# A post-norm attention and channel-mix layer on eight cores: the sum of gated value and y computed by VectorE instead of GpSimd

## Chip, cores and metric

The kernel runs on the 8 cores of one Trainium2 chip, each with its own share of the tokens and with no traffic between cores. The metric is the device time in microseconds of the slowest core. Engines are named as in the profile: PE is TensorE, DVE is VectorE, ACT is ScalarE, POOL is GpSimd, SP is SyncE, which here only issues DMAs.

## What is computed

One layer, in float32, over x of shape 16 x 1024 x 512; each core has two sequences of 1024 tokens.

```python
x = layernorm(x + attention(x))
x = layernorm(x + channel_mix(x))

def attention(x):          # 16 heads of 32
    q, k, v = split(x @ Wqkv.T + bqkv)
    q, k = rope(rmsnorm(q, gq)), rope(rmsnorm(k, gk))
    vk  = sum over tokens of [v, 1] (outer) relu(k)
    res = vk applied to relu(q)
    out = res[:-1] / (res[-1] + 1e-6)
    return rmsnorm(out @ Wout.T + bout, gout)

def channel_mix(x):
    xr = mu_r * x + (1 - mu_r) * x_prev      # x_prev: the token before
    xk = mu_k * x + (1 - mu_k) * x_prev
    return sigmoid(xr @ W_r.T) * (square(relu(xk @ W_k.T)) @ W_v.T)
```

## The kernel before

A core has 16 tiles of 128 tokens; a tile is held as 128 x 512 floats. Every matrix product is made of three products of high and low parts (lines 404, 406 and 407, inside the helper `product`), so each operand needs a high part, which ACT rounds, and a low part, which DVE or POOL gets by subtraction. The program of each engine is written out by hand, slot by slot; slots are counted by `s`, and each engine works strictly in its written order, held only by semaphores.

Slots 0 to 15 compute q, k and v of tile `s`, and from slot 9 on also the attention output of tile `s - 9`. From slot 16 (`MIX_START`) the channel mix runs in 8 blocks of two tiles (256 tokens), two slots to a block: the **first slot** of block b and the **second slot**. The attention tail of the later tiles (7 to 15) goes on in these slots up to the first slot of block 4. In the last three blocks only the channel mix is left.

What happens around the change, in the order of a block:

- PE, first slot: the two key products of block b (`key_product`, psum_q; they wait for `d_ml`, DVE's low parts of xk, L1093), the attention product, the receptance product of tile 2b (psum_k; in block order it waits for `p_ml`, POOL's low parts of xr, L1365). Second slot: the value products of both tiles (psum_kv and psum_v) and the second receptance product.
- ACT rounds mixed inputs to their high part (`mixed_high`, L772), squares the key activation (`key_act`, L778 to L783), takes the sigmoid (`gate_of`, L788), and writes y and the output rows (`normalised`, L792).
- DVE: `gated(t)` (L1105) multiplies the value product of tile t by its gate into z. `z_stats(t)` takes the row statistics of z by BATCH_NORM_STATS2 (L1054) and an aggregate (L1056). `mixed` (L1086) makes the mixed inputs of the next block, eight 128 x 256 instructions to a block, `mixed_low` (L1093) and `key_low` (L1098) the low parts, `h_stats` the statistics of the attention residual, `y_transpose` (L1066) the 32 x 32 transposes of y that go through memory (`y_mid`) and come back as yT; it waits until the previous tile's blocks have left. `q_denominator` begins with q_prod (L1018).
- POOL: `z_residual(t)` (L1359) adds y to z between DVE's `gated(t)` and `z_stats(t)`. `residual(n)` (L1319) adds x to the attention output. `inverse_std` and `mean_shift` (L1324, L1327, L1332) work on 128 x 1 columns, `o_rms` (L1310, L1313) likewise; DVE's `o_norm` (L1049) waits for the latter.

The last tile (15) is not touched by the change: DVE already adds y to its two halves itself (`last_stats`, L1122).

Of the kernel before, what the change touches and what calls it, by code (L numbers as in the profile page):

```python
# [25 lines left out]
ALU = mybir.AluOpType  # L26
# [15 lines left out]
def need(eng, sem, count):  # L42

    if count > 0:
        eng.wait_ge(sem, count)
# [6 lines left out]
def postnorm_layer(nc, x, x_T, w_kqv, b_kqv, g_kq, w_out, b_out, g_out, w_ffn, mu_rk,  # L52
# [12 lines left out]
    BT = 2  # L65
# [7 lines left out]
    Y_RING = 10  # L73
# [13 lines left out]
    def sem(name):  # L87
        return ctx.enter_context(nc.semaphore(name))
# [21 lines left out]
    with ctx:  # L110
# [47 lines left out]
        gate, z, z_out = cut([P, 2, D]), cut([P, 2, D]), cut([P, 2, D])  # L158
# [94 lines left out]
        t_u, a_u, a_uh, a_us, d_ul = (sem(n) for n in ("t_u", "a_u", "a_uh", "a_us", "d_ul"))  # L253
        t_r, a_g, t_w, d_z, p_z, d_zr = (sem(n) for n in ("t_r", "a_g", "t_w", "d_z", "p_z", "d_zr"))
        d_zs, d_zm, p_zv, p_zi, p_zh, a_zo, d_zo = (
# [366 lines left out]
        def _(act):  # L622
# [172 lines left out]
            def y_write(n):  # L795
                act.wait_ge(p_sh, n + 1)
                need(act, p_z, n - Y_RING + 1)
                normalised(0, y[:, n % Y_RING, :], h_sum[:, n % 2, :], n, a_yw)
# [155 lines left out]
        def _(dve):  # L954
# [146 lines left out]
            def gated(t):  # L1101
# [3 lines left out]
                nc.vector.tensor_tensor(z[:, t % 2, :], psum_w[t % 2][:, :], gate[:, t % 2, :], ALU.mult).then_inc(d_z, 1)  # L1105

            def z_stats(t):
                dve.wait_ge(p_z, t + 1)
                row_stats(1, z[:, t % 2, :], t, d_zs, d_zm)
# [75 lines left out]
            for s in range(MIX_START, SLOTS):  # L1185
# [25 lines left out]
                elif not second:  # L1211
# [9 lines left out]
                    if m is not None:  # L1221
                        h_stats(m)
                    key_low(b, 1)
                    z_stats(BT * b - 1)
                    if key_mix_ahead(b + 1):
# [4 lines left out]
                else:  # L1230
# [25 lines left out]
                    if b + 1 < BLOCKS:  # L1256
                        for i in range(KC, 2 * KC):
                            mixed(b + 1, i)
                    z_stats(BT * b)

        @block.gpsimd
        def _(pool):
# [93 lines left out]

            def z_residual(t):
                pool.wait_ge(d_z, t + 1)
                nc.gpsimd.tensor_tensor(z[:, t % 2, :], z[:, t % 2, :], y[:, t % Y_RING, :], ALU.add).then_inc(p_z, 1)  # L1359

            def mixed_low(b, i):
# [32 lines left out]
            for s in range(MIX_START, SLOTS):  # L1394
# [16 lines left out]
                elif not second:  # L1411
# [4 lines left out]
                    if b + 1 < BLOCKS:  # L1416
                        token_before(b + 1)
                    z_residual(BT * b - 1)
                    if m is not None:
# [6 lines left out]
                else:  # L1426
# [4 lines left out]
                    if m is not None:  # L1431
                        residual(m)
                        inverse_std(0, m, d_mv, p_ve, p_is)
                        mean_shift(0, m, p_is, p_sh)
                    z_residual(BT * b)
                    if tail_tile(s + 1) is not None:
# [58 lines left out]
```

## Time and profile before

| | us |
|---|---|
| the three runs shown | 383.92, 384.18, 364.2 |
| their median | 383.92 |
| the profiled execution | 364.01 |
| its span, slowest core (core 1) | 362.2 |
| spans of the eight cores | 358.8 to 362.2 |

The time of an execution is the span of its slowest core and some 1.8 us around it. The profile describes one execution; times in the timeline count from the start of the core's span. A matmul row's duration is longer than the step from one matmul to the next, since matmuls are pipelined.

### The profile page before, as it was taken

How to read it: one execution, taken by the hardware profiler on the slowest of the kernel's cores; microseconds unless marked ns; L12 is line 12 of the kernel's file. 1: busy time of each engine (PE TensorE's matmuls, PEld its weight loads, DVE VectorE, ACT ScalarE, POOL GpSimd, SP SyncE). 2: the span in 40 equal slices, each digit the busy share in tenths (PEclk: the TensorE clock that was granted, in tenths of full speed). 3: DMA queues.
4: the chain of work that ended last, by engine and by line, in shares of the span. 5: the costliest groups of instructions: out<-in, count | busy, mean ns of one | idle time of the engine just before them, and what ended most of it. 6: DMA issues, size and time to landing. Idle time of an engine off the chain costs nothing.

```text
span 362.2 us, 6460 instructions; the slowest of 8 cores (358.8 to 362.2 us)
## 1 busy us (share of the span) xinstructions
PE 344.6 (95%) x2167; PEld 282.2 (78%) x2167; DVE 272.4 (75%) x455; ACT 226.3 (62%) x462; POOL 191.7 (53%) x295
## 2 busy tenths in 40 slices
PE   8999999999999999999999999999999997978993
PEld 5787888878677888888687898888887976766983
DVE  3768656555879878986699999999999658475634
ACT  5867566558566565654886585684874965736741
POOL 2037744444336657657663386495593864417352
PEclk9999999999999999999999999999999999999998
DMA  7996101111101231137305142423414414133011
GB/s 178 318 316 177 31 32 30 31 29 60 58 3 58 61 87 31 48 78 213 102 6 110 43 103 88 80 70 96 99 56 118 99 59 80 52 95 65 32 58 58
DMA packets 54947, 30.84 MB, mean 85 GB/s; under 512 B 35585, under 2 KB 44417, under 8 KB 54914
## 3 DMA queue, kind: packets, MB, share of 16 engines
q1 hardware_dynamic: 54914, 30.43, 31.3%
q8 instruction: 17, 0.28, 0.3%
q14 instruction: 16, 0.13, 0.1%
HBM read 22.03 MB, written 8.39 MB: 84 GB/s over the span
## 4 chain that ended last, share of the span: by engine, by line
PE 50%; DVE 20%; POOL 10%; issue 8%; ACT 6%; DMA 4%; SPq 1%; DVEq 0%; POOLq 0%; ACTq 0%
DVE area L1086 6%; PE psum_k L404 5%; PE psum_k L406 5%; PE psum_k L407 5%; PE psum_q L404 4%; PE psum_q L407 4%; PE psum_q L406 4%; PE psum_v L404 4%; PE psum_v L406 4%; PE psum_v L407 4%; POOL wa_lo L1365 3%; DVE q_prod L1018 2%; PE psum_o L404 2%; DMA y_mid<-y_blocks 2%; PE psum_o L407 2%
## 5 line engine op out<-in xcount | busy, mean ns | idle before, releaser
L1267 POOL TENSOR_TENSOR area<-area 128x256 f32<-128x256 f32 x32 | 24.1, 774 | 49.3 <-DVE area L988 49.3
L404 PE MATMUL psum_q<-wa_hi,key_hi 128*128 128x256 f32 x128 | 36.7, 287 | 6.1 <-DVE wa_lo L1093 6.1
L772 ACT ACTIVATE wa_hi<-area 128x512 fp32r<-128x512 f32 x32 | 19.6, 625 | 36.0 <-DVE area L1086 36.0
L404 PE MATMUL psum_v<-wa_hi,area_r 128*128 128x512 f32 (+1 forms) x92 | 36.9, 401 | 0.0
L406 PE MATMUL psum_q<-wa_lo,key_hi 128*128 128x256 f32 x128 | 36.2, 283 | 0.0
L407 PE MATMUL psum_q<-wa_hi,key_lo 128*128 128x256 f32 x128 | 36.2, 283 | 0.0
L406 PE MATMUL psum_v<-wa_lo,area_r 128*128 128x512 f32 (+1 forms) x92 | 35.5, 386 | 0.0
L407 PE MATMUL psum_v<-wa_hi,area_r 128*128 128x512 f32 (+1 forms) x92 | 35.4, 385 | 0.0
L1086 DVE SCALAR_TENSOR_TENSOR area<-area,mu 128x256 f32<-128x256 f32 x64 | 34.0, 586 | 0.0
L1324 POOL TENSOR_SCALAR var_eps<-mean_var 128x1 f32<-128x1 f32 x32 | 11.0, 342 | 42.9 <-DVE mean_var L1056 40.1
L1359 POOL TENSOR_TENSOR area<-area,y 128x512 f32<-128x512 f32 x15 | 20.9, 1396 | 23.1 <-DVE area L1105 23.1
L1267 POOL TENSOR_TENSOR q_ring<-area 128x256 f32<-128x256 f32 x32 | 23.9, 766 | 14.1 <-DVE area L988 14.1
L404 PEld LDWEIGHTS psum_q<-wa_hi,key_hi 128*128 128x128 f32 x128 | 24.5, 191 | 7.6 <-issue 7.5
L1319 POOL TENSOR_TENSOR h_sum<-h_sum,x_res 128x512 f32<-128x512 f32 x16 | 22.4, 1403 | 10.7 <-DVE h_sum L1049 10.7
L1098 DVE TENSOR_TENSOR area_r<-area,area_r 128x512 fp32r<-128x512 f32 x16 | 18.8, 1176 | 11.9 <-ACT area L783 11.9
L404 PE MATMUL psum_k<-wa_hi 128*128 128x512 f32 x64 | 25.3, 396 | 2.4 <-POOL wa_lo L1365 2.4
L760 ACT ACTIVATE area<-area,mu_rest 128x256 f32<-128x256 f32 x56 | 24.5, 499 | 3.8 <-DMA area<-y_mid 3.8
L404 PE MATMUL psum_k<-wa_hi,area_r 128*128 128x512 f32 x64 | 25.4, 398 | 1.1 <-DVE wa_lo L958 1.1
L404 PE MATMUL psum_o<-fold_hi,qT_hi 128*128 128x512 f32 x64 | 25.8, 403 | 0.2
L404 PE MATMUL psum_q<-wa_hi,area_r 128*128 128x512 f32 x64 | 25.4, 398 | 0.0
L406 PE MATMUL psum_o<-fold_lo,qT_hi 128*128 128x512 f32 x64 | 25.0, 390 | 0.0
L406 PE MATMUL psum_k<-wa_lo,wa_hi 128*128 128x512 f32 x64 | 25.0, 390 | 0.0
(184 smaller groups left out, 1057.1 us busy)
## 6 DMA issues: line engine op xcount, KB each, us to landing
area<-x_T SPq DMA_DIRECT2D x16, 256.0 KB, 2.9
x_res<-x SPq DMA_DIRECT2D x16, 256.0 KB, 2.9
y_mid<-y_blocks SPq DMA_DIRECT2D x64, 64.0 KB
area<-y_mid SPq DMA_DIRECT2D x64, 64.0 KB, 2.7
out<-area SPq DMA_DIRECT2D x15, 256.0 KB, 2.1
y<-w_kqv SPq DMA_DIRECT2D x8, 256.0 KB, 6.6
y<-w_ffn SPq DMA_DIRECT2D x6, 256.0 KB, 9.3
q_ring<-w_kqv SPq DMA_DIRECT2D x4, 256.0 KB, 8.2
```

The lines of the kernel that those rows point to most:

```text
L404: nc.tensor.matmul(psum, lhs_hi(c), rhs_hi(c), start=(c == 0 and not onto), stop=False, skip_group_check=onto)
L406: nc.tensor.matmul(psum, lhs_hi(c), rhs_lo(c), start=False, stop=False, skip_group_check=onto)
L407: last = nc.tensor.matmul(psum, lhs_lo(c), rhs_hi(c), start=False, stop=(c == KC - 1), skip_group_check=onto)
L760: nc.scalar.activation((mix_k, mix_r)[i // KC][:, c], yT[:, b % 2, c, 0:BLK], ACT.Copy, scale=mu_rest[:, 1 - i // KC, c:c + 1]).then_inc(a ...
L772: nc.scalar.activation(hi[:, c:c + 2], mix[:, c:c + 2], ACT.Copy).then_inc(a_m, 1)
L1086: nc.vector.scalar_tensor_tensor(out=mix, in0=y_part, scalar=mu[:, 1 - i // KC, c:c + 1], in1=rest, op0=ALU.mult, op1=ALU.add).then_inc(d_ ...
L1098: nc.vector.tensor_tensor(uT_lo[:, 2 * i:2 * i + 2], act_u[:, i], f32(uT_hi[:, 2 * i:2 * i + 2]), ALU.subtract).then_inc(d_ul, 1)
L1267: last = nc.gpsimd.tensor_tensor(parts[0][:, :, side], parts[1][:, :, side], parts[2][:, :, 1 - side], ALU.add)
L1319: nc.gpsimd.tensor_tensor(h_sum[:, n % 2, :], h_sum[:, n % 2, :], x_res[:, n % 2, :], ALU.add) \
L1324: nc.gpsimd.tensor_scalar(var_eps[:, place, n:n + 1], mean_var[:, place, n, 1:2], LN_EPS, None, ALU.add).then_inc(eps_added, 1)
L1359: nc.gpsimd.tensor_tensor(z[:, t % 2, :], z[:, t % 2, :], y[:, t % Y_RING, :], ALU.add).then_inc(p_z, 1)
L1365: nc.gpsimd.tensor_tensor(xr_lo[:, c], mix_r[:, c], f32(xr_hi[:, c]), ALU.subtract).then_inc(p_ml, 1)
```

## The change

`z_residual(t)` for tiles 0 to 14 becomes an instruction of DVE. It waits for DVE's own `gated(t)` through semaphore `d_z`, and signals a new semaphore `d_zy`, which replaces `p_z`: the statistics wait for it, and so does ACT's write into the ring of y. In the first slot it stands behind `key_low(b, 1)`, in the second behind all of `mixed(b + 1, ...)`, each time directly ahead of `z_stats`. POOL's two calls are gone.

```diff
--- before.py
+++ after.py
@@ -251,7 +251,7 @@
         p_c, p_d, p_mu, a_p = sem("p_c"), sem("p_d"), sem("p_mu"), sem("a_p")
         d_m, a_m, d_ml, p_ml = sem("d_m"), sem("a_m"), sem("d_ml"), sem("p_ml")
         t_u, a_u, a_uh, a_us, d_ul = (sem(n) for n in ("t_u", "a_u", "a_uh", "a_us", "d_ul"))
-        t_r, a_g, t_w, d_z, p_z, d_zr = (sem(n) for n in ("t_r", "a_g", "t_w", "d_z", "p_z", "d_zr"))
+        t_r, a_g, t_w, d_z, d_zy, d_zr = (sem(n) for n in ("t_r", "a_g", "t_w", "d_z", "d_zy", "d_zr"))
         d_zs, d_zm, p_zv, p_zi, p_zh, a_zo, d_zo = (
             sem(n) for n in ("d_zs", "d_zm", "p_zv", "p_zi", "p_zh", "a_zo", "d_zo"))
 
@@ -794,7 +794,7 @@
 
             def y_write(n):
                 act.wait_ge(p_sh, n + 1)
-                need(act, p_z, n - Y_RING + 1)
+                need(act, d_zy, n - Y_RING + 1)
                 normalised(0, y[:, n % Y_RING, :], h_sum[:, n % 2, :], n, a_yw)
 
             def z_write(t):
@@ -1104,8 +1104,12 @@
                 need(dve, a_zo, t - 1)
                 nc.vector.tensor_tensor(z[:, t % 2, :], psum_w[t % 2][:, :], gate[:, t % 2, :], ALU.mult).then_inc(d_z, 1)
 
+            def z_residual(t):
+                dve.wait_ge(d_z, t + 1)
+                nc.vector.tensor_tensor(z[:, t % 2, :], z[:, t % 2, :], y[:, t % Y_RING, :], ALU.add).then_inc(d_zy, 1)
+
             def z_stats(t):
-                dve.wait_ge(p_z, t + 1)
+                dve.wait_ge(d_zy, t + 1)
                 row_stats(1, z[:, t % 2, :], t, d_zs, d_zm)
 
             def last_stats():
@@ -1221,6 +1225,7 @@
                     if m is not None:
                         h_stats(m)
                     key_low(b, 1)
+                    z_residual(BT * b - 1)
                     z_stats(BT * b - 1)
                     if key_mix_ahead(b + 1):
                         for i in range(KC):
@@ -1256,6 +1261,7 @@
                     if b + 1 < BLOCKS:
                         for i in range(KC, 2 * KC):
                             mixed(b + 1, i)
+                    z_residual(BT * b)
                     z_stats(BT * b)
 
         @block.gpsimd
@@ -1353,10 +1359,6 @@
                 pool.wait_ge(a_pv, TILES)
                 nc.gpsimd.tensor_tensor(diff[:, c], yT[:, 0, c, 1:BLK + 1], yT[:, 0, c, 0:BLK], ALU.subtract) \
                     .then_inc(p_d, 1)
-
-            def z_residual(t):
-                pool.wait_ge(d_z, t + 1)
-                nc.gpsimd.tensor_tensor(z[:, t % 2, :], z[:, t % 2, :], y[:, t % Y_RING, :], ALU.add).then_inc(p_z, 1)
 
             def mixed_low(b, i):
 
@@ -1415,7 +1417,6 @@
                         residual(m)
                     if b + 1 < BLOCKS:
                         token_before(b + 1)
-                    z_residual(BT * b - 1)
                     if m is not None:
                         inverse_std(0, m, d_mv, p_ve, p_is)
                         mean_shift(0, m, p_is, p_sh)
@@ -1432,7 +1433,6 @@
                         residual(m)
                         inverse_std(0, m, d_mv, p_ve, p_is)
                         mean_shift(0, m, p_is, p_sh)
-                    z_residual(BT * b)
                     if tail_tile(s + 1) is not None:
                         o_rms(tail_tile(s + 1))
                     inverse_std(1, BT * b, d_zm, p_zv, p_zi)
```

On DVE, second slot of block 2 (tile 4), where L1086 are `mixed`, L1093 `mixed_low`, and `stats<-area` the statistics of z. Before:

```order
L1093 TENSOR_TENSOR wa_lo<-area,wa_hi 128x2x256 [waits a_m] x2
L1086 SCALAR_TENSOR_TENSOR area<-area,mu 128x256 [waits a_p] x4
L1054 BN_STATS stats<-area 128x6 [waits d_zm,p_z]
L1056 BN_AGGR mean_var<-stats 128x2 [waits d_zs]
L1049 SCALAR_TENSOR_TENSOR h_sum<-psum_o,rms,gain_o 128x512 [waits a_yw,p_ro]
```

and with the change:

```order
L1086 SCALAR_TENSOR_TENSOR area<-area,mu 128x256 [waits a_p] x4
L1109 TENSOR_TENSOR area<-area,y 128x512 [waits d_z]
L1054 BN_STATS stats<-area 128x6 [waits d_zm,d_zy]
L1056 BN_AGGR mean_var<-stats 128x2 [waits d_zs]
L1049 SCALAR_TENSOR_TENSOR h_sum<-psum_o,rms,gain_o 128x512 [waits a_yw,p_ro]
```

The sum, L1109 in the changed file, comes in after the last four `mixed` and ahead of the statistics, which now wait for DVE's own semaphore.

On DVE, first slot of block 3 (tile 5), where L1098 is `key_low` and `stats<-h_sum` the attention statistics. Before:

```order
L1054 BN_STATS stats<-h_sum 128x6 [waits d_mv,p_h]
L1056 BN_AGGR mean_var<-stats 128x2 [waits d_st]
L1098 TENSOR_TENSOR area_r<-area,area_r 128x512 [waits a_us,a_uh]
L1054 BN_STATS stats<-area 128x6 [waits d_zm,p_z]
L1056 BN_AGGR mean_var<-stats 128x2 [waits d_zs]
L1066 STREAM_TRANSPOSE y_blocks<-y 128x4x4x32 [waits y_out,a_yw]
```

and with the change:

```order
L1054 BN_STATS stats<-h_sum 128x6 [waits d_mv,p_h]
L1056 BN_AGGR mean_var<-stats 128x2 [waits d_st]
L1098 TENSOR_TENSOR area_r<-area,area_r 128x512 [waits a_us,a_uh]
L1109 TENSOR_TENSOR area<-area,y 128x512 [waits d_z]
L1054 BN_STATS stats<-area 128x6 [waits d_zm,d_zy]
L1056 BN_AGGR mean_var<-stats 128x2 [waits d_zs]
```

Here the sum stands between `key_low(b, 1)` and the statistics of z, ahead of `y_transpose`.

On POOL, the first slot of block 3 and the residual that opens its second slot; 1324, 1327 and 1332 are `inverse_std` and `mean_shift`, 1310 and 1313 `o_rms`. Before:

```order
L1319 TENSOR_TENSOR h_sum<-h_sum,x_res 128x512 [waits res_loaded0,d_on]
L1343 MEMSET area 128x4 [waits y_back1,d_m]
L1359 TENSOR_TENSOR area<-area,y 128x512 [waits d_z]
L1324 TENSOR_SCALAR var_eps<-mean_var 128x1 [waits d_mv]
L1327 TENSOR_TENSOR inv_std<-var_eps,half 128x1 [waits p_ve]
L1332 TENSOR_SCALAR shift<-mean_var,inv_std 128x1 [waits p_is]
L1310 TENSOR_SCALAR mean_sq<-sum_sq 128x1 [waits a_so]
L1313 TENSOR_TENSOR rms<-mean_sq,half 128x1 [waits p_mo]
L1324 TENSOR_SCALAR var_eps<-mean_var 128x1 [waits d_zm]
L1327 TENSOR_TENSOR inv_std<-var_eps,half 128x1 [waits p_zv]
L1332 TENSOR_SCALAR shift<-mean_var,inv_std 128x1 [waits p_zi]
L1319 TENSOR_TENSOR h_sum<-h_sum,x_res 128x512 [waits res_loaded1,d_on]
```

and with the change (the lines are shifted by 6):

```order
L1325 TENSOR_TENSOR h_sum<-h_sum,x_res 128x512 [waits res_loaded0,d_on]
L1349 MEMSET area 128x4 [waits y_back1,d_m]
L1330 TENSOR_SCALAR var_eps<-mean_var 128x1 [waits d_mv]
L1333 TENSOR_TENSOR inv_std<-var_eps,half 128x1 [waits p_ve]
L1338 TENSOR_SCALAR shift<-mean_var,inv_std 128x1 [waits p_is]
L1316 TENSOR_SCALAR mean_sq<-sum_sq 128x1 [waits a_so]
L1319 TENSOR_TENSOR rms<-mean_sq,half 128x1 [waits p_mo]
L1330 TENSOR_SCALAR var_eps<-mean_var 128x1 [waits d_zm]
L1333 TENSOR_TENSOR inv_std<-var_eps,half 128x1 [waits p_zv]
L1338 TENSOR_SCALAR shift<-mean_var,inv_std 128x1 [waits p_zi]
L1325 TENSOR_TENSOR h_sum<-h_sum,x_res 128x512 [waits res_loaded1,d_on]
```

The sum L1359 is gone from between the small copy or memset and `inverse_std`; everything behind it keeps its order.

## Rows read from the trace of the kernel before

**Rows 1.** The page: head, and busy time of the engines (share, instructions).

```profile
span 362.2 us, 6460 instructions; the slowest of 8 cores (358.8 to 362.2 us)
...
PE 344.6 (95%) x2167; PEld 282.2 (78%) x2167; DVE 272.4 (75%) x455; ACT 226.3 (62%) x462; POOL 191.7 (53%) x295
```

**Rows 2.** All cores: span and granted clock, core 0.

```profile
core 0: 358.8 us, clock 0.997
```

**Rows 3.** Stretches of core 1: us, then PE, PEld, DVE, ACT, POOL busy.

```profile
230.05:254.20 24.15, 23.30 (x129) 20.09 (x128) 23.19 (x39) 15.95 (x32) 15.78 (x23) 1.00 0.35 88
```

**Rows 4.** Who PE waited for, 206 to 285 us: total, times, longest.

```profile
PE psum_q L404 <- DVE wa_lo L1093: 2.5, 3, 0.9
```

**Rows 5.** Who PE waited for, 285 to 330 us.

```profile
PE psum_q L404 <- DVE wa_lo L1093: 3.6, 2, 2.1
PE psum_k L404 <- POOL wa_lo L1365: 2.4, 2, 1.2
```

**Rows 6.** Timeline of DVE, core 1, block 2: start, duration, line, idle before.

```profile
241.75 0.18 DVE L1056 BATCH_NORM_AGGREGATE mean_var<-stats 128x2 f32<-128x6 f32 x1
241.85 1.11 DVE L1098 TENSOR_TENSOR area_r<-area,area_r 128x512 fp32r<-128x512 f32 x1
242.88 0.68 DVE L1054 BATCH_NORM_STATS2 stats<-area 128x6 f32<-128x512 f32 x1
243.60 0.18 DVE L1056 BATCH_NORM_AGGREGATE mean_var<-stats 128x2 f32<-128x6 f32 x1
...
244.88 0.75 DVE L1049 SCALAR_TENSOR_TENSOR h_sum<-psum_o,rms,gain_o 128x512 f32<-128x512 f32 x1 [0.49 <-POOL rms L1313]
...
246.15 1.82 DVE L1018 SCALAR_TENSOR_TENSOR q_prod<-q_ring,k_sum 128x512 f32<-128x512 f32 x1
...
251.08 0.84 DVE L1086 SCALAR_TENSOR_TENSOR area<-area,mu 128x256 f32<-128x256 f32 x2
...
252.45 1.90 DVE L1086 SCALAR_TENSOR_TENSOR area<-area,mu 128x256 f32<-128x256 f32 x2
```

**Rows 7.** Timeline of POOL, core 1, the same block.

```profile
241.13 1.29 POOL L1359 TENSOR_TENSOR area<-area,y 128x512 f32<-128x512 f32 x1
242.50 0.54 POOL L1324 TENSOR_SCALAR var_eps<-mean_var 128x1 f32<-128x1 f32 x1
...
246.13 1.28 POOL L1319 TENSOR_TENSOR h_sum<-h_sum,x_res 128x512 f32<-128x512 f32 x1
...
252.61 1.46 POOL L1359 TENSOR_TENSOR area<-area,y 128x512 f32<-128x512 f32 x1 [0.96 <-DVE area L1105]
```

**Rows 8.** Timeline of DVE, core 0: its three q_prod in second slots.

```profile
221.58 0.68 DVE L1018 SCALAR_TENSOR_TENSOR q_prod<-q_ring,k_sum 128x512 f32<-128x512 f32 x1
...
244.87 0.68 DVE L1018 SCALAR_TENSOR_TENSOR q_prod<-q_ring,k_sum 128x512 f32<-128x512 f32 x1
...
268.02 0.68 DVE L1018 SCALAR_TENSOR_TENSOR q_prod<-q_ring,k_sum 128x512 f32<-128x512 f32 x1
```

**Rows 9.** Timeline of POOL, core 0: the same residual.

```profile
244.87 1.84 POOL L1319 TENSOR_TENSOR h_sum<-h_sum,x_res 128x512 f32<-128x512 f32 x1
```

**Rows 10.** One line, L1098, core 1: minimum, median and maximum duration in ns.

```profile
L1098 DVE TENSOR_TENSOR area_r<-area,area_r x16: 683/1108/1783, 193.4 to 347.3; 128x512 fp32r<-128x512 f32 x16
```

**Rows 11.** Timeline of DVE, core 1, block 4 to 6.

```profile
298.77 0.71 DVE L1066 STREAM_TRANSPOSE y_blocks<-y 128x512 f32<-128x512 f32 x1 [2.53 <-DMA y_mid<-y_blocks]
...
301.18 2.70 DVE L1086 SCALAR_TENSOR_TENSOR area<-area,mu 128x256 f32<-128x256 f32 x4
...
309.38 1.50 DVE L1098 TENSOR_TENSOR area_r<-area,area_r 128x512 fp32r<-128x512 f32 x1 [1.59 <-ACT area L783]
...
332.42 1.64 DVE L1086 SCALAR_TENSOR_TENSOR area<-area,mu 128x256 f32<-128x256 f32 x4
```

**Rows 12.** Timeline of POOL, core 1, blocks 5 and 6.

```profile
305.98 2.97 POOL L1365 TENSOR_TENSOR wa_lo<-area,wa_hi 128x512 fp32r<-128x512 f32 x2
...
333.04 0.66 POOL L1327 TENSOR_TENSOR inv_std<-var_eps,half 128x1 f32<-128x1 f32 x1
```

## Prediction

> **What bounds the kernel now.** I read the page's head first: PE is busy 344.6 of 362.2 us, DVE 272.4, POOL 191.7 [rows 1]. PE has little left to win, so the next view is who PE waits for. Before 206 us the change does nothing but for the sum of tile 0, so only the channel mix counts. There, from 206 to 285 us, PE waits three times for DVE's `mixed_low` (L1093), 2.5 us in all, once at the start of each of blocks 2, 3 and 4 [rows 4]. From 285 to 330 us it waits twice more for the same line, 3.6 us, at blocks 5 and 6, and twice for POOL's L1365, 1.2 us each [rows 5]. After 330 us PE waits for nobody until the last tile. That is the pool to win from: 8.5 us at the most.
>
> The stretches show why DVE is late: in a steady block of 24.15 us DVE is busy 23.19 and PE 23.30 [rows 3]. Both are nearly full, and DVE sets the pace. Part of DVE's busy time is standing still. A pair of `mixed` takes 0.84 us at 251.08 and 1.90 us at 252.45, where POOL's z_residual runs from 252.61 [rows 6, 7]. `key_low` takes 0.68 us at best [rows 10], but 1.11 us at 241.85, against z_residual at 241.13. q_prod takes 1.82 us on core 1, where POOL's residual began 0.02 us ahead of it (246.13 against 246.15), and 0.68 us on core 0, where both begin at 244.87 and POOL's takes 1.84 [rows 6 to 9]. So a DVE instruction with two SBUF inputs and a large POOL instruction exclude each other: one stands until the other is done. Core 0 won this race in its three steady blocks (0.68 us from 221.58 to 268.02 [rows 8]) and ends at 358.8 us; core 1, with the lost race, ends at 362.2 [rows 1, 2]. The cores differ mostly by that.
>
> **What the change removes, adds and moves.** It removes 15 POOL additions (1.29 and 1.46 us in rows 7) and adds 15 DVE additions of 128 x 512.
>
> *Price of one addition on DVE.* No such row exists before. The nearest is an uncontended `key_low`, the same shape with two SBUF inputs, 0.68 us. The statistics behind it wait for its result; the aggregate that waits so for the statistics starts 0.72 us after them (242.88 to 243.60 [rows 6]), so I take 0.72 us. Below, back-to-back instructions overlap by some 0.08 us, so 0.60 is the lower end; the upper end is the contended `key_low`, 1.78 [rows 10].
>
> *Second slot (7 middle tiles and tile 0, the even ones).* The second pair of `mixed` loses 1.06 us to z_residual (1.90 - 0.84), in all of these slots: the four take 2.70 us at 301.18 and 1.64 us at 332.42 [rows 11]. That goes, and 0.72 comes in, but behind `mixed_low`. So L1093 comes 1.06 us earlier within its slot, and the slot as a whole gets 0.34 shorter on DVE.
>
> *First slot (odd tiles).* Take as zero the aggregate of h_stats at 241.75. Now: key_low 1.11, z_stats, aggregate, y_transpose, an idle 0.49 us for POOL's `o_rms`, and `o_norm` at +3.13. Changed: key_low starts at +0.10 and costs 0.60 (0.43 less), the sum 0.72, so `o_norm` can start at +2.86. POOL, freed of 1.29 us, has its scale ready at about +2.7: `inverse_std` can start at +0.28 and the chain from it to the scale lasts 2.38 (from 242.50 in rows 7 to `o_norm` at 244.88). So the 0.49 wait goes; `o_norm` is 0.27 earlier. Next, POOL's residual starts at about +3.95 and q_prod at +4.13: the race is lost on every core, but 0.1 us less is stood still. Sum of the first slot on core 1: -0.37 at the end of q_prod. A core that wins the race today has a block of 23.29 us (221.58 to 244.87 [rows 8]), 0.87 less than core 1; it loses that, so there the first slot is 0.87 - 0.37 = 0.5 longer.
>
> *Block by block on core 1.* DVE's ring becomes 24.15 - 0.34 - 0.37 = 23.44 us, PE's need is 24.15 - 0.85 = 23.30. L1093 of block 2 comes 0.34 + 0.37 + 1.06 = 1.77 us earlier, of block 3 2.48, of block 4 3.19, and PE needs at most 0.9 of it per block, 2.5 by the third [rows 4]: these three waits vanish. In block 4 the DVE chain has gained 4 x 0.34 + 3 x 0.37 = 2.47; its first slot has no race and no idle time to give back, so it costs 0.72 - 0.43 = +0.29. What starts block 5 is a chain: z_stats, four `mixed`, y_transpose, the way of y to memory, the next y_transpose (298.77, idle 2.53 for that DMA), then L1093 [rows 11]. It is 2.47 - 0.29 = 2.18 us earlier. PE is 2.5 earlier there, so 0.3 becomes wait again: PE gains 2.18.
>
> *Block 5.* Its L1098 at 309.38 took 1.50 us between POOL's L1365 (to 308.95) and z_residual. ACT's inputs come about 1 us earlier; L1365 ends at 308.95 - 0.34 = 308.61; then 0.62 for key_low and 0.72 for the sum give z_stats at 309.95 instead of 310.81: 0.86 earlier. By the same chain through memory block 6 starts 0.86 earlier: -3.04 in all. *Block 6.* PE's wait for L1365 follows z_stats of the second slot, which is 0.34 earlier: -3.38. From there PE is full to the end. The last tile's work is unchanged.
>
> **Sum:** 364.0 - 3.4 = 360.6 us. A core like core 0 gets 4 x (-0.34) + 3 x 0.5 + 0.29 - 0.86 - 0.34 = -0.8 and ends near 358.0; all cores end within some 1 us. The sum is made against the profiled execution, 364.01 us. The median of the three runs shown, 383.92, is of executions 20 us longer, of which I have no trace; 364.2 is the run like the profiled one.
>
> What ACT waits for is nowhere later: its write of y needs the sum of tile n - 10, long done. SP's queue has no instruction moved.
>
> **A rule weighed.** POOL's 128 x 1 instructions don't hold DVE: four `mixed` at 332.42 take 1.64 us, with POOL's L1327 beside them at 333.04, stretched to 0.66 [rows 11, 12]; without such a neighbour it is the same 0.41 each. The Trainium skill (SBUF — State Buffer, on the shared port pair) says that a DVE instruction with two SBUF inputs and a GpSimd instruction that reads SBUF take an exclusive lock, the loser blocked for the whole instruction. By that rule, the trace agrees for the large pairs (1.06 us lost by the two `mixed`), and the new sum would also stand behind the small `inverse_std`: 363.9, worked out as the first rival. By the row at 332.42 it does not: 360.6.
>
> **Rivals.**
> - *Small instructions block too.* In the first slot the sum meets POOL's `inverse_std` (L1327, 0.66 us [rows 12]). If it stands behind it each time, six first slots up to block 6 cost 0.55 each, 3.3 us: 363.9. Against: the row at 332.42. Chance 0.12.
> - *DVE wins the race for q_prod.* My margin is 0.18 us. Then DVE's ring is shorter by about 1 and PE's 23.30 is the pace; block 5 can start as soon as PE is there, 2.5 and the wait of 1.5 that it had (3.6 - 2.1 in rows 5), -4.0 instead of -2.2: 360.6 - 1.8 = 358.8. Chance 0.13.
> - *DVE becomes slower (the other side).* Place: DVE in steady blocks. If the 1.06 and 0.43 us are not standing for the port (say, memory traffic slows these lines as well), each sum costs 0.72 and only the idle 0.49 of three slots comes back: 5 x 0.72 + 3 x (0.72 - 0.49) = +4.3 up to block 5, then 0.72 each for blocks 5 and 6: 369.7. It decides as soon as the pair of `mixed` stays above some 1.6 us. Core 0 and core 1 side by side speak against it. Chance 0.04.
> - *The gain dissolves.* The return of y through memory starts block 5 and 6 whatever DVE does, or another core stays at its time: 362.5. For: the idle 2.53 us at 298.77. Against: that DMA starts from DVE's own y_transpose. Chance 0.08.
>
> **How the numbers follow.** The forecast has the remaining 0.63: 360.6 us. The range reaches from the won race, 358.8, with half a microsecond for the spread of runs, to the first rival: 358.3 to 364.0. Within 2% (7.3 us, about what a measurement of this kernel can tell from no change) lie all cases as computed; only a mixture of price errors goes beyond: faster 0.03, same 0.93, slower 0.04.
>
> **What would show it.** Right: the second pair of `mixed` at 0.84 us; the new L1109 at about 0.68; PE's waits for L1093 at blocks 2 to 4 gone, those at blocks 5 and 6 still about 1.5 to 1.8 each; `o_norm` without its 0.49 of idle; q_prod at 1.7 on all cores, whose spans lie closer together. Wrong: a new sum of 1.2 us or more, a DVE idle time ahead of it, or PE waits at blocks 2 to 4.

## The result and the profile after

The changed kernel's time stands to the one of before as 0.996, with a 95% interval of 0.9943 to 0.9977: some 1.5 us less, where 3.4 were forecast. Its undisturbed executions took 362.2, 362.73 and 363.03 us; the median of all nine, 382.49, counts six in which one die ran at a lower clock, as some executions of before did too, and is not used. The profiled execution took 362.73 us. Its page, the head and the busy time:

```profile
span 360.6 us, 6460 instructions; the slowest of 8 cores (358.7 to 360.6 us)
...
PE 344.5 (96%) x2167; PEld 283.5 (79%) x2167; DVE 272.5 (76%) x470; ACT 226.7 (63%) x462; POOL 174.1 (48%) x280
```

DVE has 15 instructions more and yet the same busy time as before (272.4 in [rows 1]): 15 times 0.69 came in, and about as much of standing still went. POOL lost 17.6 us. The cores, with their granted clock:

```profile
core 0: 359.4 us, clock 0.996
core 1: 360.6 us, clock 0.995
...
core 4: 358.7 us, clock 0.995
...
core 7: 360.3 us, clock 0.986
```

Core 0 got slower by 0.6 us (358.8 in [rows 2]), core 1 faster by 1.6. Who PE of core 1 waited for, from 206 to 285 us and from 285 to 330 us (total, times, longest):

```profile
PE psum_q L404 <- DVE wa_lo L1093: 0.7, 2, 0.4
...
PE psum_q L404 <- DVE wa_lo L1093: 4.6, 2, 2.3
PE psum_k L404 <- POOL wa_lo L1367: 1.3, 1, 1.3
```

Against [rows 4] the waits of blocks 2 to 4 went from 2.5 to 0.7 us. Against [rows 5] those of blocks 5 and 6 rose from 3.6 to 4.6: half of what was won upstream is waited away there. The wait for POOL's L1365 (now L1367) is gone in block 5. 0.3 us of it went because POOL is earlier (core 4 waits 0.91 us for 1.21), the rest because PE of core 1 came later to that product, at the lower clock shown below. DVE's timeline of core 1 in block 2, as [rows 6]:

```profile
241.23 0.18 DVE L1056 BATCH_NORM_AGGREGATE mean_var<-stats 128x2 f32<-128x6 f32 x1
241.32 0.68 DVE L1098 TENSOR_TENSOR area_r<-area,area_r 128x512 fp32r<-128x512 f32 x1
241.91 0.69 DVE L1109 TENSOR_TENSOR area<-area,y 128x512 f32<-128x512 f32 x1
242.63 0.69 DVE L1054 BATCH_NORM_STATS2 stats<-area 128x6 f32<-128x512 f32 x1
...
243.46 0.69 DVE L1066 STREAM_TRANSPOSE y_blocks<-y 128x512 f32<-128x512 f32 x1
244.22 0.75 DVE L1049 SCALAR_TENSOR_TENSOR h_sum<-psum_o,rms,gain_o 128x512 f32<-128x512 f32 x1
...
245.48 1.82 DVE L1018 SCALAR_TENSOR_TENSOR q_prod<-q_ring,k_sum 128x512 f32<-128x512 f32 x1
...
251.80 0.86 DVE L1086 SCALAR_TENSOR_TENSOR area<-area,mu 128x256 f32<-128x256 f32 x2
```

The new sum is L1109, and the statistics start 0.72 us behind it (241.91 to 242.63). `key_low` went from 1.11 to 0.68, the second pair of `mixed` from 1.90 to 0.86, and the idle 0.49 ahead of `o_norm` is gone. But `o_norm` comes 2.99 us behind the aggregate, not 2.86, and q_prod still takes 1.82. POOL's timeline of the same time, as [rows 7], tells why; its lines are now numbered 6 higher:

```profile
241.50 0.58 POOL L1330 TENSOR_SCALAR var_eps<-mean_var 128x1 f32<-128x1 f32 x1 [0.86 <-DVE mean_var L1056]
242.16 0.86 POOL L1333 TENSOR_TENSOR inv_std<-var_eps,half 128x1 f32<-128x1 f32 x1
243.13 0.27 POOL L1338 TENSOR_SCALAR shift<-mean_var,inv_std 128x1 f32<-128x1 f32 x1
...
243.63 0.55 POOL L1319 TENSOR_TENSOR rms<-mean_sq,half 128x1 f32<-128x1 f32 x1
...
245.47 1.29 POOL L1325 TENSOR_TENSOR h_sum<-h_sum,x_res 128x512 f32<-128x512 f32 x1
```

`inverse_std` (L1333) starts 0.25 us behind DVE's new sum and takes 0.86, on every core and in all three steady blocks; before, the same instruction took 0.57 there. POOL's chain to the scale starts at +0.27 (forecast +0.28), but lasts 2.72 us (241.50 to 244.22) instead of 2.38. The residual (L1325) starts 0.01 us ahead of q_prod, which stands until it is done.

A third thing, beside the held POOL instruction and the race for q_prod, is in block 5. PE's timeline of core 1 there, and the stretches around it (us, then PE, PEld, DVE, ACT, POOL busy, granted clock, DMA share, GB/s):

```profile
299.09 0.55 PE L404 MATMUL psum_q<-wa_hi,key_hi 128*128 128x256 f32 x1 [2.35 <-DVE wa_lo L1093]
299.44 0.42 PE L406 MATMUL psum_q<-wa_lo,key_hi 128*128 128x256 f32 x1
299.65 0.42 PE L407 MATMUL psum_q<-wa_hi,key_lo 128*128 128x256 f32 x1
...
302.30 0.28 PE L404 MATMUL psum_q<-wa_hi,key_hi 128*128 128x256 f32 x1
302.42 0.28 PE L406 MATMUL psum_q<-wa_lo,key_hi 128*128 128x256 f32 x1
```

```profile
295.00:300.00 5.00, 2.65 (x12) 2.07 (x11) 2.58 (x6) 1.93 (x5) 1.05 (x3) 0.87 0.28 87
300.00:302.50 2.50, 2.50 (x15) 2.50 (x14) 2.47 (x7) 1.37 (x3) 0.00 (x0) 0.58 0.37 97
```

PE stood still for 2.35 us; then the granted clock was 0.58 (mostly the lower level, 1.2 of 2.4 GHz), and the matmuls followed each other after 0.21 us (299.44 to 299.65) instead of 0.12 (302.30 to 302.42). Core 4, for comparison, waited 2.10 us and went on at full clock:

```profile
298.67 0.35 PE L404 MATMUL psum_q<-wa_hi,key_hi 128*128 128x256 f32 x1 [2.10 <-DVE wa_lo L1093]
298.86 0.28 PE L406 MATMUL psum_q<-wa_lo,key_hi 128*128 128x256 f32 x1
```

```profile
300.00:302.50 2.50, 2.50 (x23) 2.50 (x23) 2.47 (x6) 1.79 (x3) 0.00 (x0) 1.00 0.44 105
```

15 matmuls against 23 in the same 2.5 us. Cores 1, 2, 3, 5 and 7 show this fall, cores 0, 4 and 6 do not; before no core did. (Cores 2 and 7 show a second one at block 6, 0.50 from 320 to 322.5 us.) The slow key products reach the next block through ACT: DVE's two `key_low` of block 5 waited 1.56 and 1.92 us for ACT's squares on core 1, and 0.98 and 0.86 on core 4.

To set the runs side by side I use PE's steps: from the first key product of a block (the first PE row psum_q<-wa_hi,key_hi) to that of the next block, and beside them DVE's step, from `gated` of tile 2 to `gated` of tile 4 (L1105 with psum_kv). All are of core 1, with q_prod of the second slots.

| kernel | PE block 2 to 3 | 3 to 4 | 4 to 5 | 5 to 6 | 6 to 7 | DVE 2 to 4 | q_prod |
|---|---|---|---|---|---|---|---|
| before | 24.14 | 24.01 | 21.09 | 20.76 | 18.51 | 24.15 | 1.82 |
| after | 23.49 | 23.71 | 21.97 | 20.58 | 18.26 | 23.71 | 1.82 |
| e1_busy | 23.00 | 23.55 | 21.76 | 19.32 | 18.27 | 23.71 | 1.83 |
| e4_none | 23.00 | 23.00 | 19.46 | 19.10 | 17.48 | 22.69 | 1.83 |
| e5_qfirst | 23.00 | 23.00 | 20.63 | 19.17 | 18.27 | 23.10 | 0.68 |
| e7_ytr | 23.00 | 23.00 | 19.46 | 16.69 | 17.33 | 22.76 | 0.68 |
| e8_ytr_qfirst | 23.00 | 23.00 | 19.46 | 16.66 | 17.32 | 22.39 | 0.68 |
| e10_before_ytr | 24.16 | 24.02 | 19.45 | 17.52 | 17.67 | 24.17 | 1.83 |
| e11_before_qfirst | 23.00 | 23.00 | 20.29 | 20.08 | 18.50 | 23.03 | 0.68 |

On core 1 block 1 begins at 206.87 us before and 206.91 after, block 4 at 279.11 and 277.12, block 5 at 300.20 and 299.09. So 2 us are won up to block 4, and 0.9 of them are given back by the start of block 5.

### The profile page after: what moved, and what is told of

The parts are those of the page before. It is cut to its first block, busy times and chain, and to the rows that moved or that the text cites. A ratio compares the mean times of both kernels' runs of the same rounds, so it can differ in the third digit from the quotient of the medians.

```text
span 360.6 us, 6460 instructions; the slowest of 8 cores (358.7 to 360.6 us)
## 1 busy us (share of the span) xinstructions
PE 344.5 (96%) x2167; PEld 283.5 (79%) x2167; DVE 272.5 (76%) x470; ACT 226.7 (63%) x462; POOL 174.1 (48%) x280
## 4 chain that ended last, share of the span: by engine, by line
PE 47%; DVE 26%; issue 7%; DMA 5%; POOL 5%; ACT 4%; SPq 4%; DVEq 0%; POOLq 0%; ACTq 0%
PE psum_k L404 5%; DVE area L1086 4%; PE psum_k L407 4%; PE psum_k L406 4%; PE psum_q L404 4%; PE psum_q L406 4%; PE psum_q L407 4%; PE psum_v L404 4%; PE psum_v L406 3%; PE psum_v L407 3%; DVE stats L1054 3%; DVE q_prod L1018 3%; PE psum_o L404 2%; DVE area_r L1098 2%; DMA y_mid<-y_blocks 2%
## 5 line engine op out<-in xcount | busy, mean ns | idle before, releaser
L1273 POOL TENSOR_TENSOR area<-area 128x256 f32<-128x256 f32 x32 | 24.1, 774 | 50.1 <-DVE area L988 50.1
L1325 POOL TENSOR_TENSOR h_sum<-h_sum,x_res 128x512 f32<-128x512 f32 x16 | 22.5, 1406 | 11.2 <-DVE h_sum L1049 11.2
L1086 DVE SCALAR_TENSOR_TENSOR area<-area,mu 128x256 f32<-128x256 f32 x64 | 26.8, 475 | 0.0
L1098 DVE TENSOR_TENSOR area_r<-area,area_r 128x512 fp32r<-128x512 f32 x16 | 15.9, 991 | 13.6 <-ACT area L783 13.6
L406 PEld LDWEIGHTS psum_q<-wa_lo,key_hi 128*128 128x128 f32 x128 | 25.2, 197 | 0.1
L407 PEld LDWEIGHTS psum_q<-wa_hi,key_lo 128*128 128x128 f32 x128 | 25.1, 196 | 0.0
```

Source lines behind the costliest of these rows:

```text
L406: nc.tensor.matmul(psum, lhs_hi(c), rhs_lo(c), start=False, stop=False, skip_group_check=onto)
L407: last = nc.tensor.matmul(psum, lhs_lo(c), rhs_hi(c), start=False, stop=(c == KC - 1), skip_group_check=onto)
L1086: nc.vector.scalar_tensor_tensor(out=mix, in0=y_part, scalar=mu[:, 1 - i // KC, c:c + 1], in1=rest, op0=ALU.mult, op1=ALU.add).then_inc(d_ ...
L1098: nc.vector.tensor_tensor(uT_lo[:, 2 * i:2 * i + 2], act_u[:, i], f32(uT_hi[:, 2 * i:2 * i + 2]), ALU.subtract).then_inc(d_ul, 1)
L1273: last = nc.gpsimd.tensor_tensor(parts[0][:, :, side], parts[1][:, :, side], parts[2][:, :, 1 - side], ALU.add)
L1325: nc.gpsimd.tensor_tensor(h_sum[:, n % 2, :], h_sum[:, n % 2, :], x_res[:, n % 2, :], ALU.add) \
```

## The experiments

The theories: (A) the sum's price and the stalls it removes are as forecast, and what is missing went into POOL's held instruction, the race for q_prod and the clock fall at block 5; (B) the missing part is another cost of the sum, or a pace set elsewhere (PE or memory).

**Is it the clock fall?** e1_busy fills PE's waits of blocks 5 and 6 with matmuls of ones, into a part of PSUM that is not in use.

```diff
+                    if b in KEEP_BUSY:                  # {5: 6, 6: 3}
+                        pe.wait_ge(d_qT, TILES)
+                        for _ in range(KEEP_BUSY[b]):
+                            nc.tensor.matmul(psum_t[:, :], ones_r[:, 0:P], ones_r[:, :], start=True, stop=True)
                     for i in range(PAIRS):
                         key_product(b, i)
```

> The changed kernel, with matmuls of ones into the free bank psum_t ahead of the key products of blocks 5 (six) and 6 (three); nothing else. In the changed kernel PE came early to block 5, stood still 2.1 to 2.4 us, and on five of eight cores the granted clock then fell to 1.2 GHz for some 2.5 us (0.58 between 300 and 302.5 us on core 1). Theory (the earlier PE pays with its clock): the wait at block 5 shrinks to about 1 us, the clock stays at 1.00 on all cores from 290 to 330 us, key products of block 5 run at 0.12 us a step from the first, and the slowest core ends 1.0 to 1.4 us earlier than the changed kernel's: 361.4 us, ratio to the kernel before 0.993. Rival (the missing 1.6 us were lost in DVE's steady blocks and in the chain through memory alone): same time as the changed kernel, 362.6 us.

Measured: 0.995 (0.9937 to 0.9964), at a median of some 362.0 us. The same stretches of core 1 as above:

```profile
295.00:300.00 5.00, 4.24 (x27) 3.55 (x26) 3.49 (x7) 1.17 (x4) 0.55 (x2) 1.00 0.29 92
300.00:302.50 2.50, 2.50 (x23) 2.50 (x23) 2.43 (x6) 2.31 (x5) 0.22 (x1) 1.00 0.54 111
```

From 290 to 330 us the clock is 1.00 on all cores, and PE's step from block 5 to 6 is 19.1 to 19.4 us on all eight, where after had 20.1 to 20.6 on the five with the fall and 19.1 to 19.5 on the other three. So in this kernel the fall costs these five cores some 1.1 us each (20.35 on average against 19.26 of the three), and keeping PE busy removes it. The whole was expected at 361.4 us and gained less, because the slowest core of the profiled execution is now core 7 with 360.6 us: its first `gated` came at 204.3, 0.4 to 1.5 us later than the others', and two of its steady steps took 24.1. The intervals of e1_busy and after overlap; the mechanism is shown core by core, its worth for the slowest core is not.

**Which half of the sums pays?** e2_even leaves on DVE only the sums of even tiles (second slots), e3_odd only those of odd tiles (first slots); the others go back to POOL with their old semaphore.

```diff
+def on_dve(t):
+    return t % 2 == 0          # e3_odd: == 1
...
             def z_residual(t):                    # POOL
+                if on_dve(t):
+                    return
```

> Only the even tiles' sums (second slots) are DVE's; those of the odd tiles stay with POOL. Theory (the gain is the pair of mixed in second slots, the first slot brings next to nothing): DVE's steady block loses 0.31 us against before, to 23.85; first slots as before, with 0.49 us idle ahead of o_norm. Steady waits of PE at blocks 2 to 4 shrink from 0.85 to about 0.5 each; block 5 starts 1.2 us earlier than before; 362.4 to 363.0 us, as the changed kernel. Rival (both halves needed): 363.5, no better than half of the change's gain.

> Only the odd tiles' sums (first slots) are DVE's; those of the even tiles stay with POOL. Theory: the second pair of mixed still takes 1.9 us beside POOL's sum, o_norm no longer idles 0.49 us, the steady block on a core that lost the race for q_prod is 24.15 - 0.15 = 24.0 us, and a core that won it today loses it and gets 0.7 us a block slower. The slowest core gains 0 to 0.5 us: 363.5 to 364.5, the fast cores end 1 to 2 us later than before. Rival (the first slot carries the gain of 0.37 a block as predicted): 362.8.

Measured: the two executions of e2_even that can be compared took 361.97 and 362.17 us, spans of the second 358.2 to 360.4; two are too few for an interval, and they lie where after lies. DVE's first steady step, from `gated` of tile 0 to that of tile 2, is 23.86 us where the race is lost, 22.97 where it is won (before 24.16 and 23.28): -0.30 each time, against the forecast -0.34. e3_odd came to 1.0009 (0.9995 to 1.0023), the time of before, with steps of 24.02 (lost) and 23.40 (won, cores 4 and 6; core 7 has 24.31, with a transpose idle for 1.08 us in it): -0.14 and +0.12. The two halves, -0.30 and -0.14, add up to after's 23.71. In the whole time, all of the gain that can be measured is that of the second slot. (Both runs have the clock fall too, at block 5: e2_even on cores 0, 1 and 2, e3_odd on cores 3, 5 and 7; the steps of DVE above lie ahead of it.) Why the first gives so little is seen on POOL: L1346 is `inverse_std` here, in e3_odd beside DVE's sum (L1122), in e2_even beside none.

```profile
244.44 0.69 DVE L1122 TENSOR_TENSOR area<-area,y 128x512 f32<-128x512 f32 x1
```

```profile
244.68 0.86 POOL L1346 TENSOR_TENSOR inv_std<-var_eps,half 128x1 f32<-128x1 f32 x1
```

```profile
242.74 0.57 POOL L1346 TENSOR_TENSOR inv_std<-var_eps,half 128x1 f32<-128x1 f32 x1
```

The first two rows are e3_odd's, core 2, the third e2_even's, core 3. 0.86 beside the sum and 0.57 without it: it is POOL that stands, by 0.29 us. The same holds on all cores and in all three steady blocks of both runs.

**What is the sum's whole price, and is PE the pace?** e4_none has no sum of y for tiles 0 to 14 on any engine, so its output is not the layer's.

```diff
             def z_residual(t):
-                dve.wait_ge(d_z, t + 1)
-                nc.vector.tensor_tensor(z[:, t % 2, :], z[:, t % 2, :], y[:, t % Y_RING, :], ALU.add).then_inc(d_zy, 1)
+                pass                              # who waited for d_zy waits for d_z
```

> The sum z + y is left out for tiles 0 to 14, so neither engine adds; the rest is the changed kernel. It prices the sum on DVE. Theory: every DVE block is 1.4 us shorter than in the changed kernel (about 22.3 of its own work), so PE's 23.3 us is the pace in the steady blocks on all cores; block 5 still starts through memory. Core 1 would start block 5 about 2.5 us earlier than the kernel before and PE's wait there is under 1.5 us on all cores; 359.5 us. If PE again arrives early and stands over 2.1 us, the clock falls again and the time is 360.5 or more. Rival (DVE's adds cost nothing since DVE has room): same time as the changed kernel.

Measured: 0.9803 (0.9785 to 0.9822), 357.24 us, some 5.5 us below after, and 2 us lower than expected. DVE's steady steps are 22.69 us, 1.02 below after's, so two sums cost there 1.02 and not 1.44: without the sum `o_norm` waits 0.49 us again for its scale. PE's steady steps are 23.00, every time to 0.01 us, and with no wait in them; the same 23.00 stands in four other kernels of the table, whatever DVE does. That is PE's pace. The expectation and the forecast had taken it as 23.30, from PE's waits and busy time of before. PE does not wait at block 5 here, but 1.6 to 2.3 us at block 6, and there the clock fell on cores 0, 2, 3 and 7.

**The race for q_prod.** e5_qfirst puts q_prod of second slots directly behind `o_norm`, ahead of `q_low` (0.67 us behind `o_norm`'s start instead of 1.26); e6_qfirst_busy is e5_qfirst with e1_busy's matmuls; e11_before_qfirst is the same edit in the kernel before.

```diff
                     if m is not None:
                         o_norm(m)
                     if n is not None:
+                        if n + 1 < TILES:
+                            q_product(n + 1)
                         q_low(n)
                         if n + 1 < TILES:
-                            q_denominator(n + 1)
+                            q_denominator(n + 1, begun=True)
```

> The changed kernel, with DVE's q_prod ahead of q_low instead of behind it in every second slot, so that POOL's residual can't have begun when q_prod starts. Theory (in the changed kernel DVE paces the steady block with 23.71 us, of which 1.15 is the lost race for q_prod, lost by 0.01 us): q_prod takes 0.68 us in all second slots, POOL's residual 1.8; the steady block falls to 22.7 to 22.9 us on all cores, and PE arrives at block 5 with more to wait (over 2.4 us), so the granted clock falls there on nearly all cores, which gives 1.1 us back. 360.9 us, ratio 0.991. Rival (PE's need of 23.3 us is the pace, as the prediction had it): steps of 23.3 us, 361.8.

> As e5_qfirst, and with six and three matmuls of ones ahead of blocks 5 and 6, as in e1_busy. Clock theory: steady steps as in e5_qfirst, the clock stays at 1.00 from 290 to 330 us, the step from tile 8 to tile 10 is 19.1 to 19.3 us on every core instead of 20.1 to 20.6: 359.9 us, 1.0 under e5_qfirst. Rival (the clock costs nothing on the slowest core): same as e5_qfirst.

> The kernel before, with q_prod ahead of q_low in second slots, as e5_qfirst has it on the changed kernel (0.988). Theory (the race for q_prod costs the cores that lose it 0.87 us a block and is separate from the change): all cores step by 23.0 to 23.3 us, spans within 1.5 us of each other, 361.3 us, ratio 0.992; the change on top of it is worth 1 to 1.5 us. Rival (the change's whole gain was a luckier race): 360.7 or less, as e5_qfirst.

Measured: e5_qfirst 0.9883 (0.9856 to 0.9909), e6_qfirst_busy 0.9867 (0.9844 to 0.989), e11_before_qfirst 0.9901 (0.9884 to 0.9917). e5_qfirst's q_prod on DVE and the residual on POOL, core 6:

```profile
243.99 0.68 DVE L1015 SCALAR_TENSOR_TENSOR q_prod<-q_ring,k_sum 128x512 f32<-128x512 f32 x1
```

```profile
244.76 1.29 POOL L1331 TENSOR_TENSOR h_sum<-h_sum,x_res 128x512 f32<-128x512 f32 x1
```

q_prod is through before the residual starts; it is 0.68 us on every core in all three, and PE's steady steps are 23.00 (in e11_before_qfirst up to 23.37 on cores 5 and 6). I had expected the clock fall to stay in e5_qfirst and e6_qfirst_busy to remove it. In e5_qfirst's profiled execution there was none to remove (PE waited at most 1.4 us at block 5); its execution of 360.73 us has a mean clock of 0.987 on its slowest core, as cores 2 and 7 of after have with the fall. The two runs are the same within their intervals, and e6_qfirst_busy is no clean test: its six matmuls of ones themselves set the start of block 5, a step of 20.84 on all cores but one (20.87), where e5_qfirst has 19.73 to 20.97. The edit alone gives as much as with the change, 0.9901 and 0.9883, intervals overlapping; I had expected the change to be worth 1 to 1.5 us on top of it, and the time without it, 360.6, is the rival's. With the race won either kernel is at PE's pace in the steady blocks, and there is little left there for the sum's move to win. What then sets block 5 is the transfer: the second transpose of e5_qfirst waits for it in every block (core 6, block 2, below), and PE's step 4 to 5 stays at 20.63 where e7_ytr has 19.46.

```profile
248.50 0.71 DVE L1070 STREAM_TRANSPOSE y_blocks<-y 128x512 f32<-128x512 f32 x1 [0.77 <-DMA y_mid<-y_blocks]
```

**The place of y_transpose.** e7_ytr moves one call of after in the first slot: y_transpose goes from behind z_stats and the `mixed` to directly behind `key_low`. Then `inverse_std` runs beside the transpose and no longer beside the sum, and y leaves earlier for memory.

```diff
                     key_low(b, 1)
+                    if s - Y_LAG < TILES:
+                        y_transpose(s - Y_LAG)
                     z_residual(BT * b - 1)
                     z_stats(BT * b - 1)
                     if key_mix_ahead(b + 1):
                         for i in range(KC):
                             mixed(b + 1, i)
-                    if s - Y_LAG < TILES:
-                        y_transpose(s - Y_LAG)
```

> The changed kernel, with y_transpose directly behind key_low(b, 1) in first slots, ahead of the sum, the statistics and mixed. Theory (blocks 5 and 6 start at the end of the chain y_transpose, memory, y_transpose, L1093, and the sum lengthens what stands ahead of it): y_transpose starts about 3 us earlier in blocks 4 and 5, DVE's idle time for y_mid there (2.4 and 5.5 us) shrinks by as much, PE's waits at blocks 5 and 6 fall from 2.3 and 2.2 us to under 0.8, the clock stays at 1.00; steady steps 23.6 to 23.7. 359.0 us, ratio 0.986. Rival (ACT's and POOL's chain starts these blocks, y_transpose only hides it): waits of 1.5 us and more stay, 362.

Measured: 0.9732 (0.9709 to 0.9756), 354.69 us, the best version of all and below both kernels. DVE and POOL of core 3, its slowest:

```profile
241.80 0.70 DVE L1066 STREAM_TRANSPOSE y_blocks<-y 128x512 f32<-128x512 f32 x1
242.43 0.65 DVE L1109 TENSOR_TENSOR area<-area,y 128x512 f32<-128x512 f32 x1
...
244.04 0.75 DVE L1049 SCALAR_TENSOR_TENSOR h_sum<-psum_o,rms,gain_o 128x512 f32<-128x512 f32 x1
...
245.30 0.68 DVE L1018 SCALAR_TENSOR_TENSOR q_prod<-q_ring,k_sum 128x512 f32<-128x512 f32 x1
```

```profile
242.05 0.57 POOL L1333 TENSOR_TENSOR inv_std<-var_eps,half 128x1 f32<-128x1 f32 x1
242.72 0.49 POOL L1338 TENSOR_SCALAR shift<-mean_var,inv_std 128x1 f32<-128x1 f32 x1
...
245.32 1.81 POOL L1325 TENSOR_TENSOR h_sum<-h_sum,x_res 128x512 f32<-128x512 f32 x1
```

`inverse_std` takes 0.57 beside the transpose, but now `mean_shift` (L1338) meets the sum and takes 0.49 for 0.27; `o_norm` comes 2.92 us behind the aggregate (241.12), and q_prod starts 0.02 us ahead of the residual, which now takes 1.81. On every core and in all steady blocks q_prod takes 0.68. DVE's steady steps are 22.74 to 22.78 us on every core. PE waits for nobody from 206 to 345 us (the view has no row for that stretch), since y is back in time: these are core 1's second transposes of blocks 4 and 5, which in after stood at 297.66, idle 2.39, and at 318.24, idle 5.48.

```profile
292.40 0.69 DVE L1066 STREAM_TRANSPOSE y_blocks<-y 128x512 f32<-128x512 f32 x1
```

```profile
309.51 0.71 DVE L1066 STREAM_TRANSPOSE y_blocks<-y 128x512 f32<-128x512 f32 x1 [1.88 <-DMA y_mid<-y_blocks]
```

I had expected 359.0 us. Of core 1's 8.3 us against after, 1.2 lie in the steps from block 2 to 4, 2.5 in that from 4 to 5, 3.9 in that from 5 to 6 and 0.9 in that from 6 to 7 (the rest is -0.2): the large part is the waits of blocks 5 and 6 and the clock fall, which I had counted too low.

**With both, and without the change.** e8_ytr_qfirst is e7_ytr with e5_qfirst's edit, e10_before_ytr is e7_ytr's move in the kernel before.

> Both of e5_qfirst and e7_ytr. Theory: they add up, since one shortens the steady blocks and the other the starts of blocks 5 and 6: steady steps 22.8 us, 356.5 us, ratio 0.979. Rival (the earlier PE meets the next limit, the y blocks that leave for memory: in the changed kernel y_transpose already waited 0.4 us for y_mid in one steady block of core 7): steps stay at 23.3 and more, 358.5.

> The kernel before (sums on POOL), with y_transpose directly behind key_low(b, 1) in first slots, ahead of z_stats and mixed; e7_ytr is the same edit with the sums on DVE and took 0.973. Theory (the order of y_transpose is worth most by itself, and the change adds its 0.3 us a block for mixed and 1 us in the late blocks to it): steady steps 23.1 to 23.6, the second pair of mixed 1.9 us, 356.8 us, ratio 0.980. Rival (with y_transpose early the sum is better on POOL, since DVE is then the fullest engine): 354 us or less, ratio under 0.973.

Measured: e8_ytr_qfirst 0.9746 (0.9711 to 0.9781), the same as e7_ytr. I had expected the two edits to add up. On core 1 DVE is faster by 0.37 us a block (22.39), but every step of PE is the same as in e7_ytr to 0.03 us. The stretch from 206 to 345 us of core 1, e8_ytr_qfirst's and then e7_ytr's:

```profile
206.00:345.00 139.00, 138.86 (x790) 121.72 (x789) 112.44 (x208) 94.96 (x184) 71.28 (x111) 1.00 0.35 83
```

```profile
206.00:345.00 139.00, 138.87 (x790) 121.68 (x789) 114.43 (x209) 95.31 (x186) 72.52 (x111) 1.00 0.34 83
```

The same 790 matmuls without a gap: PE is the bound, and DVE's further gain finds nothing to shorten. In e8_ytr_qfirst the race can't be lost, where e7_ytr wins it by 0.01 or 0.02 us, and the time is the same. e10_before_ytr came to 0.9869 (0.9854 to 0.9884), 359.3 us where 356.8 was expected: its step 4 to 5 is that of e7_ytr, its steady steps those of before and not the expected 23.1 to 23.6, and on seven of the eight cores its race is lost by the same hair's breadth (core 3, DVE and POOL):

```profile
246.99 1.82 DVE L1018 SCALAR_TENSOR_TENSOR q_prod<-q_ring,k_sum 128x512 f32<-128x512 f32 x1
```

```profile
246.97 1.29 POOL L1319 TENSOR_TENSOR h_sum<-h_sum,x_res 128x512 f32<-128x512 f32 x1
```

So behind an early y_transpose the change is worth 0.9869 to 0.9732, 1.4%, where alone it is worth 0.4%: there it wins the race and brings DVE under PE's 23.00, and what it wins upstream no longer ends in PE's wait at block 5. A second y_blocks buffer, so that a transpose need not wait until the previous blocks have left, was not tried.

## Where the forecast held and which terms were mis-sized

Two terms of the sum failed. The first slot of a steady block was put at -0.37 us and measured -0.14, because DVE's new sum holds a small POOL instruction. Block 5 was put at -0.86 and measured -0.18 on the slowest core, because the forecast had no fall of PE's clock in it. Term by term:

- *Price of the sum: right.* 0.72 us was taken; 0.68 to 0.69 long, 0.72 to the statistics.
- *Second slot: right.* The pair of `mixed` gave back 1.04 us (1.90 to 0.86) for 1.06 forecast, the slot -0.30 for -0.34, by e2_even.
- *First slot, -0.37: the first term that was mis-sized.* It measured -0.14 by e3_odd, and on core 1 the end of q_prod came 6.07 us behind the aggregate for 6.22 before, -0.15. "POOL has its scale ready at about +2.7" failed: `inverse_std` stands 0.29 us behind DVE's new sum. I had weighed only whether small POOL instructions hold DVE. They do not, as forecast; DVE holds them. The Trainium skill (SBUF — State Buffer, "SBUF: two separate sides") states the exclusive lock for both sides, with whichever starts first keeping it; by that rule the 0.86 is POOL as the loser, and the trace agrees, as the sum began at 241.91 and L1333 at 242.16.
- *The race: lost as forecast, but not by 0.18 us.* In [rows 6, 7] the residual starts 1.25 us behind `o_norm` and q_prod 1.27 behind; after has 1.25 and 1.26. In after the scale is ready at 244.18 (243.63 + 0.55) and `o_norm` starts at 244.22, while POOL's next instructions follow each other without a gap up to the residual. So where `o_norm` waits for POOL's scale, both hang on that one event, and hundredths decide: after still won it in some blocks of cores 0, 2 and 6, and e7_ytr wins it everywhere, by 0.01 or 0.02. Taking the residual from the scale (+3.95) and q_prod from `o_norm` (+4.13) as if they moved apart was the mistake.
- *PE's waits at blocks 2 to 4: nearly right.* 0.7 us remained of 2.5. PE's pace is 23.00 us and not the 23.30 that the forecast used; it changed nothing here, since DVE's ring stayed above both.
- *Block 5's start, -2.18: it measured -1.11* (300.20 to 299.09, and the transpose ahead of it 298.77 to 297.66). DVE's three steady steps gave 0.45, 0.44 and 0.31 instead of 3 x 0.71; that is 0.9 of the missing 1.1: 0.66 for the three first slots, 0.12 for the second slots, and 0.14 because the third step of before was 24.01 already, not 24.15. Besides, DVE's first `gated` came at 203.8 instead of 203.5 in this execution, which the change doesn't explain, since e1_busy, with the same program up to there, has 202.8.
- *Block 5, -0.86: reached on three cores, lost on five.* PE's step from block 5 to 6 on cores 0, 4 and 6 is 0.7 to 1.0 us shorter than before (19.53 for 20.23, 19.13 for 20.09, 19.11 for 20.14). On core 1 it is 0.18 shorter, because PE came earlier, waited 2.35 us, and then went on at the lower clock. The forecast had PE's wait at 1.5 to 1.8 us and no fall. e1_busy shows the price, 1.1 us.
- *Block 6 and the end, -0.34: right.* PE still waits for POOL's low parts there, 1.29 us for 1.22. From the start of block 6 to the end core 1 gained 0.31 (1.29 less at 320.96, 1.60 less at the end).
- *All cores within 1 us: wrong.* 358.7 to 360.6. Their first `gated` lies between 203.1 and 204.2 us, and the race and the clock fall differ among them.

On core 1 it adds up: the forecast of -3.38, less 1.07 up to the start of block 5 and less 0.68 in block 5, is -1.6, the difference of the spans. Of the rivals, "the gain dissolves" had the time nearest to the outcome, and its mechanism, the return of y through memory, had a part: with y_transpose early the waits of block 5 vanish. The idle 2.53 us ahead of the transpose in [rows 11] was the row that pointed there, and I dismissed it because the transfer starts from DVE's own instruction. True, but that instruction's place in the order is what bound the start of block 5.

## What to carry to other kernels

Time won on a busy engine counts only up to the next wait that it does not shorten; so before pricing an instruction, look where the chain that starts the next stage begins (here a transpose whose result goes through memory), and place that ahead of the moved work. When two instructions compete for one resource and both hang on the same earlier event, compute the margin from that event for both: if it is a few hundredths, the outcome is open and worth an edit of its own. And a stage that arrives earlier at a fixed wait makes that wait longer, which for PE can also cost clock.

## What the runs showed of the hardware

- A small POOL instruction on 128 x 1 stands behind a DVE addition of two SBUF inputs that began before it: 0.86 us for 0.57 (`inverse_std`, after and e3_odd), 0.49 for 0.27 (`mean_shift`, e7_ytr). Beside a DVE transpose, with one input, `inverse_std` took 0.57.
- After a standstill of 2.35 us late in the kernel PE's next 12 or so matmuls of 256 columns followed each other after 0.21 us instead of 0.12, at a granted clock of 0.58. The five cores with the fall had stood still for 2.12 to 2.38 us, the three without for 2.10, 2.14 and 2.21, those of before for 1.37 to 1.68 at block 5. In other places a fall came after 1.82 us (e3_odd, core 5) and none after 2.14 (before, core 1, block 6) or 2.32 (e2_even, core 5): the length alone does not separate them, and what does is not settled. A few matmuls that feed nothing kept the clock at 1.00. Nor is the price fixed: 1.1 us in after, but in e2_even the step from block 5 to 6 is 19.9 to 20.0 us on the three cores with the fall and 19.8 to 20.2 on the others.
- Two DVE instructions of 128 x 512 with two SBUF inputs, back to back, start 0.59 us apart (241.32 to 241.91, `key_low` and the sum) though each lasts 0.68 or 0.69; an instruction that needs the result starts 0.72 behind.
